# Moving a head's weight work from the elimination steps to the chunk phase, and dealing 48 gate passes anew

### What does this kernel compute?

```python
qkvz = (x @ W_qkvz).reshape(b_, s_, NK, 2 * DK + 2 * R * DV)   # b 4, s 512, H 512, NK 16, R 2, DK = DV = 128
ba = (x @ W_ba).reshape(b_, s_, NK, 2 * R)
# q, k, v: a causal convolution of 4 taps, then silu; q, k: rms norm
beta = jax.nn.sigmoid(b_gate)
g = -jnp.exp(A_log) * jax.nn.softplus(a_gate + dt_bias)
def step(Sst, inp):
    q_t, k_t, v_t, g_t, beta_t = inp
    Sst = Sst * jnp.exp(g_t)[..., None, None]
    kv = jnp.einsum('bhk,bhkv->bhv', k_t, Sst)
    delta = (v_t - kv) * beta_t[..., None]
    Sst = Sst + k_t[..., None] * delta[:, :, None, :]
    return (Sst, jnp.einsum('bhk,bhkv->bhv', q_t, Sst))
gated = jax.nn.silu(z) * (_rms_norm(out) * norm_w)
return gated.reshape(b_, s_, VALUE_DIM) @ W_out
```

### What does the change do?

In the attention, the largest elements, the scales and the scaling of the next head's weights leave the steps and stand at the head of the chunks c of the chunk phase, in VectorE's program ahead of the wait for the state product. The three projection parts and the output weights get separate tables and separate round trips through DRAM; the loads of the projection parts are issued earlier. The gate passes of Z0 and Z1, 24 each, are dealt to the steps anew. For the first head and `w_ba`, the largest elements, the round trip and the scales are made in the first feed-forward network (row tiles t = 0 and 1); the norm phase only scales and splits the first head's weights.

```diff
+                def weights(c):
+                    if j % B == 0 and c == 0:
+                        for part in range(3):
+                            largest(part)
+                    if j % B == 1 and c == 0:
+                        scales()
+                    if j % B == 1 and c in (1, 2):
+                        scale_weights(c - 1)
+                    if j % B == 2 and c == 0:
+                        scale_weights(2)
+                        largest_out()
+                    if j % B == 3 and c == 0:
+                        scales_out()
+                    if j % B == 3 and c == 1:
+                        scale_out_weights()
...
-                if has_delta and j // B + 1 < NK:
-                    if j % B == 1:
-                        for i, s in enumerate((4, 9, 10, 13)):
-                            steps[s].append(lambda i=i: largest(i))
-                    if j % B == 2:
-                        steps[4].append(next_scales)
-                        for part, s in enumerate((9, 9, 10, 11)):
-                            steps[s].append(lambda part=part: scale_weights(part))
...
                 for c in range(CH):
+                    if has_delta and j // B + 1 < NK:
+                        weights(c)
                     if has_delta and c < CH - 1:
                         wait(dve, "s_u", (CH - 1) * j + c + 1)
...
+                def scales():
                     new = j // B + 1
+                    wait(dve, "l_most_w", 16 * new)
+                    chain(power_of_two(V, chain, mp[:, 0:3], spread_w[:], exponent))
+                    own["d_tab"].up(part_scales(V, chain, tab[:, new % 2, :], mp, rcp, factors))
+                    wait(dve, "d_tab", own["d_tab"].n)
...
-                    fill[3].append(gates_in(Z0_U, 0, 5))
-                    fill[4].append(gates_in(Z0_U, 5, 10))
-                    fill[5].append(gates_in(Z0_U, 10, 15))
+                    fill[3].append(gates_in(Z0_U, 0, 6))
+                    fill[4].append(gates_in(Z0_U, 6, 10))
+                    fill[5].append(gates_in(Z0_U, 10, 16))
...
-                    fill[6].append(gates_in(Z0_U, 15, 17))
-                    fill[7].append(gates_in(Z0_U, 17, 24))
-                    fill[8].append(gates_in(Z1_U, 0, 5))
-                    fill[9].append(gates_in(Z1_U, 5, 10))
-                    fill[10].append(gates_in(Z1_U, 10, 14))
+                    fill[6].append(gates_in(Z0_U, 16, 18))
+                    fill[7].append(gates_in(Z0_U, 18, 24))
+                    fill[8].append(gates_in(Z1_U, 0, 4))
+                    fill[9].append(gates_in(Z1_U, 4, 8))
+                    fill[10].append(gates_in(Z1_U, 8, 11))
...
-                    fill[11].append(gates_in(Z1_U, 14, 18))
-                    fill[12].append(gates_in(Z1_U, 18, 20))
-                    fill[13].append(gates_in(Z1_U, 20, 24))
+                    fill[11].append(gates_in(Z1_U, 11, 16))
+                    fill[12].append(gates_in(Z1_U, 16, 18))
+                    fill[13].append(gates_in(Z1_U, 18, 24))
...
+                        if first and t == 0:
+                            for i in {8: (0,), 13: (1,), 14: (2,), 15: (3, 4)}.get(n, ()):
+                                first_largest(i)
+                        if first and t == 1 and n == 14:
+                            first_scales()
+                        if first and t == 1 and n == 15:
+                            first_tables()
...
-                    if b == 0:
-                        pe.wait_ge(split, 3)
```

More of the change, by code:

```diff
@@ L598, in _, with power_of_two, out_scales, __init__ @@
                     pool.sem_clear(s)
-def ffn_phase(nc, tag, geo, x_dram, res_dram, y_dram, cst_in, turn_in, wts, w_dram, w_known, w_in, extra_in, rows=(), rows_in=(), stored=None):
+PART = HEADCOL // 3
+X_EXP, W_EXP, GATED_EXP = 11, 14, -23
+TINY = 2.0 ** -90
+def largest_of(V, out, raw):
+    return V.tensor_reduce(out, raw, mybir.AxisListType.X, ALU.max, apply_absolute_value=True)
+def power_of_two(V, chain, mp, spread, exponent):
+    n = mp.shape[1]
+    chain(V.tensor_reduce(mp, spread.rearrange("p q n -> p n q"), mybir.AxisListType.X, ALU.max, apply_absolute_value=True))
+    chain(V.tensor_scalar(mp, mp, TINY, None, ALU.max))
+    return V.tensor_tensor(mp.bitcast(I32), mp.bitcast(I32), exponent[:, 0:n], ALU.bitwise_and)
+def part_scales(V, chain, tab, mp, rcp, factors):
+    chain(V.reciprocal(rcp[:, 0:3], mp[:, 0:3]))
+    V.tensor_tensor(tab[:, 0:3], rcp[:, 0:3], factors[:, 0:3], ALU.mult)
+    return V.tensor_tensor(tab[:, 4:7], mp[:, 0:3], factors[:, 4:7], ALU.mult)
+def out_scales(V, chain, tab, mp, rcp, factors):
+    chain(V.reciprocal(rcp[:, 3:4], mp[:, 3:4]))
+    V.tensor_tensor(tab[:, 3:4], rcp[:, 3:4], factors[:, 3:4], ALU.mult)
+    return V.scalar_tensor_tensor(tab[:, 7:8], mp[:, 3:4], mp[:, 2:3], factors[:, 7:8], ALU.mult, ALU.mult)
+class FirstHead:
+    def __init__(self, nc, ctx, largest_dram):
+        def sb(name, shape, dt=F32):
+            return ctx.enter_context(nc.sbuf_tensor("first_" + name, shape, dt))
+        def sem(name):
+            return ctx.enter_context(nc.semaphore("first_" + name))
+        self.nw, self.factors, self.exponent = sb("nw", [P, 1]), sb("factors", [P, 8]), sb("exponent", [P, 5], I32)
+        self.most, self.mp, self.rcp = sb("most", [P, 5]), sb("mp", [P, 5]), sb("rcp", [P, 5])
+        self.tab, self.ba_tab = sb("tab", [P, 2, 8]), sb("ba_tab", [P, 2])
+        self.ba_hi, self.ba_lo = sb("ba_hi", [P, HB, P], F16), sb("ba_lo", [P, HB, P], F16)
+        self.largest_dram = largest_dram
+        self.loaded, self.cleared, self.largest, self.stored, self.back, self.ready, self.split = (
+            sem(n) for n in ("loaded", "cleared", "largest", "stored", "back", "ready", "split"))
+def ffn_phase(nc, tag, geo, x_dram, res_dram, y_dram, cst_in, turn_in, wts, w_dram, w_known, w_in, extra_in, rows=(), rows_in=(), stored=None, first=None, first_in=()):
     NT = TOK // 512
@@ L642, in ffn_phase @@
         xres = sb("xres", [P, 4, H])
+        if first:
+            raw = [rows[i // 2][:].rearrange("p c h -> p (c h)")[:, i % 2 * HB * PART:(i % 2 + 1) * HB * PART] for i in range(4)]
+            first_spread = rows[1][:].rearrange("p c h -> p (c h)")[:, 0:5 * P]
+            w_ba = sb("w_ba", [P, HB, P])
         ring = [ctx.enter_context(nc.psum_tensor(f"{tag}ring{i}", [P, 512], F32)) for i in range(3)]
@@ L703, in _ @@
                         sp.dma_start(xnext[:], xv[t + 1]).then_inc(xnext_in, 16)
+                    if first and t == 1:
+                        sp.wait_ge(first.largest, 5)
+                        sp.dma_start(first.largest_dram, first.most[:]).then_inc(first.stored, 16)
+                        sp.wait_ge(first.stored, 16)
+                        sp.dma_start(first_spread, first.largest_dram.rearrange("q n -> (q n)").partition_broadcast(P)).then_inc(first.back, 16)
                     if t >= 1:
@@ L726, in _ @@
                 nc.gpsimd.memset(iextra[:].bitcast(F32), 0.0).then_inc(iextra_set, 1)
+                if first:
+                    factors = first.factors
+                    nc.gpsimd.memset(w_ba[:], 0.0).then_inc(first.cleared, 1)
+                    nc.gpsimd.memset(factors[:, 0:4], 2.0 ** W_EXP)
+                    nc.gpsimd.memset(factors[:, 4:6], 2.0 ** (-X_EXP - W_EXP))
+                    nc.gpsimd.memset(factors[:, 6:7], 2.0 ** (-X_EXP - W_EXP - 1))
+                    nc.gpsimd.memset(factors[:, 7:8], 2.0 ** (-X_EXP - 2 * W_EXP - GATED_EXP)).then_inc(first.cleared, 1)
                 pool.wait_ge(half_set, 1)
@@ L749, in _ @@
                                 move_extra(t - 1, c)
+                    if first and t == 2:
+                        pool.wait_ge(first.ready, 2)
+                        nc.gpsimd.tensor_copy(first.ba_hi[:], w_ba[:]).then_inc(first.split, 1)
+                        pool.wait_ge(first.split, 1)
+                        nc.gpsimd.tensor_tensor(first.ba_lo[:], w_ba[:], first.ba_hi[:], ALU.subtract).then_inc(first.split, 1)
+                if first:
+                    pool.wait_ge(first.split, 2)
                 pool.wait_ge(rstd_done, 4 * NT)
@@ L784, in _ @@
                     high_xs(0, c)
+                if first:
+                    w_qkvz, w_out, w_ba_in, norm_w, bits_in = first_in
+                    for i in range(3):
+                        act.dma_start(raw[i].rearrange("p (j n) -> p j n", j=HB),
+                                      w_qkvz[:, i * PART:(i + 1) * PART].rearrange("(j p) n -> p j n", p=P)).then_inc(first.loaded, 16)
+                    act.dma_start(raw[3].rearrange("p (r n) -> p r n", r=R), w_out[0:R * D, :].rearrange("(r p) n -> p r n", p=P)).then_inc(first.loaded, 16)
+                    act.dma_start(first.nw[:], norm_w.rearrange("(p a) -> p a", a=1)).then_inc(first.loaded, 16)
+                    act.dma_start(first.exponent[:], bits_in).then_inc(first.loaded, 16)
+                    act.wait_ge(first.cleared, 1)
```

(128 more changed lines are left out.)

49 lines of the change are left out of this document (9 added, 40 removed).

### What did one profiled run look like?

How to read it: one execution, slowest core, us unless ns; L and a number is a source line. 1 busy time by engine, 2 the same in 40 slices (tenths; PEclk the granted TensorE clock), 3 DMA queues, 4 the chain that set the end, 5 groups by cost and what they waited for, 6 DMA issues and landing times. The chain is left out here.

```text
span 3735.7 us, 77363 instructions
## 1 busy us (share of the span) xinstructions
PE 3407.8 (91%) x29092; PEld 2449.2 (66%) x29092; DVE 2299.9 (62%) x4326; ACT 2091.9 (56%) x5699; POOL 2267.3 (61%) x2682
## 2 busy tenths in 40 slices
PE   5996699999999999999999999999999999996898
PEld 3884366666666666666666666666666666664687
DVE  4654566666666666666666666666666666653564
ACT  3443456665656565656566666666666665663343
POOL 2102567676767676767676767676767676763110
PEclk8998899999999999999999999999999999998999
DMA  4415111212122212121212121212121212111421
GB/s 153 127 46 86 32 62 59 83 62 80 65 77 70 72 66 75 63 79 59 83 59 83 59 83 58 83 57 83 59 84 59 83 59 83 59 68 43 167 58 35
DMA packets 211424, 272.35 MB, mean 73 GB/s; under 512 B 88944, under 2 KB 119792, under 8 KB 209904
## 3 DMA queue, kind: packets, MB, share of 16 engines
q1 hardware_dynamic: 201792, 251.50, 20.9%
q0 software_dynamic: 4464, 14.36, 1.0%
q10 hardware_dynamic: 4800, 1.56, 0.3%
HBM read 178.02 MB, written 89.16 MB: 72 GB/s over the span
## 5 line engine op out<-in xcount | busy, mean ns | idle before, releaser
L2048 ACT ACTIVATE at_t<-at_inv 128x512 f16<-128x512 f32 x768 | 460.6, 600 | 532.6 <-PE at_inv L1856 532.4
L2414 POOL TENSOR_TENSOR at_gm<-at_cst,at_gates 128x512 fp32r<-128x512 f32 x256 | 261.5, 1042 | 246.4 <-PE at_misc L1630 246.4
L2268 DVE TENSOR_TENSOR at_pml<-at_prod,at_cst 128x256 f16<-128x256 f32 x768 | 322.4, 420 | 132.2 <-PE at_prod L1630 122.2
L1630 PE MATMUL at_proj<-x_hi,at_w_hi 128*128 128x512 f16 x1024 | 388.6, 380 | 2.0 <-PEq L1170 2.0
L1630 PE MATMUL at_proj<-x_lo,at_w_hi 128*128 128x512 f16 x1024 | 389.2, 380 | 0.0
L1630 PE MATMUL at_proj<-x_hi,at_w_lo 128*128 128x512 f16 x1024 | 388.4, 379 | 0.0
L1854 PE MATMUL at_inv<-at_pml,at_t 128*128 128x64 f16 x3072 | 289.4, 195 | 98.7 <-DVE at_pml L2268 90.3
L1854 PEld LDWEIGHTS at_inv<-at_pml,at_t 128*128 128x128 f16 x3072 | 226.7, 98 | 221.6 <-DVE at_pml L2268 186.5
L1630 PE MATMUL at_prod<-at_t,at_nlhi 128*128 128x64 f16 (+1 forms) x3584 | 288.7, 197 | 23.9 <-DVE at_cv_z L2308 15.6
L2158 DVE SCALAR_TENSOR_TENSOR at_cv_v<-at_proj,at_cw,at_cv_v 128x511 f32<-128x511 f32 (+2 forms) x384 | 287.4, 749 | 21.8 <-ACT at_cv_v L1972 8.3
L2202 DVE SCALAR_TENSOR_TENSOR rows<-at_misc,at_tab,rows 128x512 f32<-128x512 f32 x256 | 191.2, 747 | 173.3 <-PE at_misc L1630 173.3
(11 more groups left out here) (323 smaller groups left out, 10160.5 us busy)
## 6 DMA issues: line engine op xcount, KB each, us to landing
rows<-x SPq DMA_DIRECT2D x64, 1024.0 KB, 5.6
x<-rows SPq DMA_DIRECT2D x64, 1024.0 KB, 4.3
at_gb<-decays SPq DMA_DIRECT2D x64, 512.0 KB, 3.7
at_raw_w<-w_qkvz SPq DMA_DIRECT2D x48, 512.0 KB, 7.7
ffn_weights<-ffn_w SPq DMA_DIRECT2D x1, 11776.0 KB, 36.6
ffn_w<-ffn_weights POOLq DMA_DIRECT2D x4, 2688.0 KB, 24.1
at_raw_o<-w_out SPq DMA_DIRECT2D x16, 512.0 KB, 3.5
f_xnext<-x_in SPq DMA_DIRECT2D x4, 1024.0 KB, 5.2
```

The lines of the kernel that those rows point to most:

```text
L1630: return nc.tensor.matmul(out, lhsT, rhs, start=start, stop=stop)
L2048: own["a_t"].up(A(grown(t16[:, s % R].rearrange("p a t -> p (a t)"), s // R), grown(psT[s % R], s // R), ACT.Copy))
L2268: own["d_p"].up(V.tensor_tensor(pml[:, level - 1, g].rearrange("p (c b a m) -> p c b a m", c=CH, a=2, m=m)[:, :, :, 0, :], psP[:, 0:S // 2 ...
L2414: last = G.tensor_tensor(gm[:, k], incl.unsqueeze(1).to_broadcast([P, CH, P]), new_gates[:, g, at:at + CH, h:h + 1].to_broadcast([P, CH, P ...
```

### How fast was the old version?

| engine | busy us | share | instructions |
|---|---|---|---|
| TensorE matmul (PE) | 3407.8 | 91% | 29092 |
| TensorE weight load (PEld) | 2449.2 | 66% | 29092 |
| VectorE (DVE) | 2299.9 | 62% | 4326 |
| ScalarE (ACT) | 2091.9 | 56% | 5699 |
| GpSimd (POOL) | 2267.3 | 61% | 2682 |

### What was predicted before the run?

The prediction took TensorE to set the time in the attention, with VectorE's mask its one large wait there. Its terms summed as 3742.7 - 91 (attention) - 12 (norm phase) + 2 (first network) = about 3642 us, between 3622 and 3668.

### Did it help?

Faster: a run takes 2.7% less time than it did.

The changed kernel takes 3643.27 us, the median of 4 runs (3642.34 to 3644.79), against 3743.11 us of the kernel before beside it: a ratio of 0.9734, 95% interval 0.9717 to 0.9751. The time is the forecast one within 2 us, but three of the terms behind it are not: the attention and the norm phase gained 27.5 us more together, and the first feed-forward network lost 33.4 us more.

What follows compares the result with a forecast made beforehand.

Steps and rivals of the forecast that it cites:

- That the moved work fits in the chunk phase: Attention's chunk phase: three reductions, 3.63 us, fit in VectorE's 4.16 us idle; one scaling, 1.33 us, in 1.76 us.
- The way to a slower kernel: Attention: weight work of some 16 us a head delays the state, 15 heads lose 240 us, about 3882 us; slower 0.03.
- That TensorE's waits for VectorE's mask give the whole loss of a head, 91 us for 15 heads: Attention: mask waits total 6.05 us a head, 91 us for 15 heads, and nearly all of it comes back.
- That dealing TensorE's passes for the z gates anew to the steps is worth zero: Attention steps: new dealing takes away no pass and plain units have no notable mask wait; zero, give or take 5 us.
- That the norm phase gives 12 us: Norm phase: TensorE's 11.8 us wait for split gate weights and VectorE's scale chain go, other waits move up; 12 us gained.
- That the first network loses 2 us: First feed-forward network: added reductions beside a busy TensorE and some DMA issues cost 2 us.

### Why the total was right and three of its terms were not

The main cause of the faster kernel is the place of the weight work in the attention, which gave 110.1 us. (A head of the attention is worked through in four units, one for each sequence; a unit has its elimination steps and then its chunk phase.) In the elimination steps VectorE's reductions, scale chains and scalings stood ahead of the mask that TensorE needed next; ahead of the state copies of the chunk phase they fill time in which VectorE was idle. With only this work put back into the steps, the changed kernel took 3770.67 us instead of 3643.27 us.

- **That the moved work fits in the chunk phase: right.** VectorE had 4.16 us idle ahead of a unit's first state copy. Three reductions of 3.47 us leave 0.78 us of it, and units keep lengths of 44.7 to 45.0 us. The way to a slower kernel, a state chain with less slack than the idle times say, did not come about.
- **That TensorE's waits for VectorE's mask give the whole loss of a head, 91 us for 15 heads: mis-sized.** The attention gained 110.1 us, 7.35 us for each head. The waits themselves were read rightly: they add up to 89.1 us over the 15 heads. They leave out what follows them. In 12 of the 15 heads the granted clock fell to about half for 3 to 4 us around the end of the longest mask wait, and the slower matmuls count as busy: 45.33 us in such a unit against 43.97 us where the clock held, some 16 us over the 12 heads. In length the drop went with about 1.1 us a unit; in seven heads the four scalings also took 6.1 us together instead of 4.83 us, as they met other GpSimd instructions. Lengths of units over all heads would have shown it: the forecast read one scaling unit, of 50.14 us, where seven others took about 52.5 us.
- **That dealing TensorE's passes for the z gates anew to the steps is worth zero: right.** With the old dealing alone put back the kernel took 3643.46 us against 3643.27 us.
- **That the norm phase gives 12 us: mis-sized.** It gave 20.4 us. The 11.8 us wait for the split gate weights went, as forecast; the wait for the gates' exponents, behind VectorE's scale chain, fell from 18.3 to 8.2 us. The forecast let other waits move up in their place, and none grew there by more than 0.6 us.
- **That the first network loses 2 us: wrong.** Up to the norm phase's first transpose 35.4 us were lost. What failed was to price the issues of transfers on ScalarE as short ones. The issue of one load took 24.28 us while the store of the feed-forward weights kept the transfer engines busy, and TensorE waited 27.8 us for the silu behind it, then ran at a granted clock of 0.50, the lower level of 1.2 GHz, for another 6 us. With the first head's seven loads issued by SyncE, ahead of that store, the kernel took 3613.48 us, and 4.9 us of the 35.4 us were left; the added reductions and the traffic cost no more than that.

The errors, 19 us and 8 us too little gain and 33 us too little loss, nearly cancel. That the total came within 2 us is luck, and alone it would have hidden all three.

The Trainium skill, page DMA: Bandwidth & Descriptors, section Issuing engines are not separate DMA queues, says that starting transfers on several engines saves only the time to initiate them, "which is usually small relative to the DMA itself". This case has the exception: 24.28 us to initiate, of 30.3 us from issue to landing. The Trainium skill, page SBUF — State Buffer, section SBUF: two separate sides, says that VectorE and GpSimd share a pair of ports, which an instruction of one can hold against the other. The traces agree: each of the attention's 120 scalings of 128x1024 elements, 60 before and 60 after, ended 0.54 to 0.60 us after the end of the GpSimd instruction that ran, or had just begun, at its start. So a scaling of the projection weights took between 0.745 and 1.749 us in the steps, with a median of 1.407 us, and 0.977 us in the median in the chunk phase. No run here took GpSimd's work away.

Open: whether the issue was held by its own queue being full or by the busy transfer engines, and why the clock fell in 12 heads and not in the other three. Neither was tried, and no run changed the clock alone: what it cost is read from the lengths of units. The norm phase's gain, too, is read from its waits; no run put that part back alone.

### What carries over to other kernels?

Work of an engine that isn't the bottleneck belongs where that engine idles, not where its next result is awaited: find the idle time ahead of each wait and compare it with the work's length. Measure a stall by the difference in length between a loop turn with it and one without, over all turns, since the listed waits miss what a fallen clock adds under busy. And count the issue of a transfer as time of the engine that issues it: on an engine whose next result TensorE awaits, beside a large store, it can cost tens of microseconds.

### What did the runs show of the hardware?

- An issue of 512 KB on ScalarE's queue took 24.28 us with 11776 KB under way at a DMA share of 0.96; on SyncE's queue, ahead of that store, the same load took 1.43 us.
- A mask wait of 2.6 us was followed by 3.6 us at a granted clock of 0.53 in the scaling unit of the sixth head, and by a clock of 1.00 in the fourth head's, at the same place of the program; 12 of 15 heads had the drop.
- 18 us more of short TensorE waits in 2100 us, none over 0.4 us, left the length of a head at 179.3 us: over 15 heads TensorE was idle 15 us longer and busy 15 us shorter with the same number of matmuls.
- A VectorE scaling of 128x1024 32-bit elements ended 0.54 to 0.60 us after the end of the GpSimd instruction that ran, or had just begun, at its start, in 120 of 120 cases; so its length, 0.745 to 1.749 us, went with how much of that instruction was left.
